# Four changes of order in a gated cross-attention and mixture-of-experts kernel

### What does this kernel compute?

```python
def attention(x, mem):            # 4 batches, 512 queries, 512 keys, 256 wide, 16 heads of 16
    kv = (mem @ W_kv).reshape(B, 512, 2, 16, 16)
    k, v = kv[:, :, 0], kv[:, :, 1]
    q = x @ W_q
    out = softmax(q k^T * 16 ** -0.5) v          # per head
    return out @ W_proj + b_proj

def ffn(x):                       # 8 experts, two chosen per token, and one shared expert
    w, idx = softmax(top_k(x @ gate_w.T, 2))
    y = sum over the two chosen e of w_e * (silu(x @ wg[e].T) * (x @ wu[e].T)) @ w_down[e].T
    return y + (silu(x @ sg_gate.T) * (x @ sg_up.T)) @ sg_down.T

x = x + tanh(g_xattn) * attention(layernorm(x), ctx)
x = x + tanh(g_ffn) * ffn(layernorm(x))
```

### What does the change do?

Four places change, all of them only in the order of instructions, with one new semaphore. At the start, the value weights are loaded ahead of tile 0 of x on the same issuing engine, and VectorE takes the statistics of tiles 1, 2 and 3 ahead of tile 0. Before slot 0, one tile of batch 3's value projection moves ahead of the first pair of unit 1's maxima, and each later piece of filling work moves one place likewise. In the last slot, one residual goes ahead of the previous unit's output steps on VectorE. After the last slot, the turns of batches 2 and 3 move behind and into parts of the shared expert's up projection, the router moves behind them, and on ScalarE the copy of batch 2's turned rows moves behind two activations.

```diff
--- before.py
+++ after.py
@@ -323,6 +323,7 @@
 
         x_in = [sem(f"x_in{b}") for b in range(B)]
         ctx_in = [sem(f"ctx_in{b}") for b in range(B)]
+        first_x_in = sem("first_x_in")
         first_ctx_in = [sem(f"first_ctx_in{c}") for c in range(DC)]
         wk_in = [sem(f"wk_in{c}") for c in range(DC)]
         wv_in, wq_in, warm_set = sem("wv_in"), sem("wq_in"), sem("warm_set")
@@ -416,8 +417,8 @@
 
             for c in range(DC):
                 sp.dma_start(ctx_sb[:, c, 0:T], ctxT[c * P:(c + 1) * P, 0:T]).then_inc(first_ctx_in[c], 16)
-            sp.dma_start(x_sb[:, 0:1, :], x_dram[:, 0:1, :]).then_inc(x_in[0], 16)
             sp.dma_start(wkv_sb[:, :, D:2 * D], w_kv.rearrange("(c p) n -> p c n", p=P)[:, :, D:2 * D]).then_inc(wv_in, 16)
+            sp.dma_start(x_sb[:, 0:1, :], x_dram[:, 0:1, :]).then_inc(first_x_in, 16)
             for b in range(1, B):
                 load_ctx(b)
                 sp.dma_start(x_sb[:, b * TB:(b + 1) * TB, :], x_dram[:, b * TB:(b + 1) * TB, :]).then_inc(x_in[b], 16)
@@ -820,7 +821,6 @@
 
             copy_rowsT(1)
             rstd_of(3)
-            copy_rowsT(2)
             def shared_silu(i, f):
                 act.wait_ge(sh_up_ps, FC * i + f + 1)
 
@@ -830,6 +830,7 @@
 
             shared_silu(0, 0)
             shared_silu(0, 1)
+            copy_rowsT(2)
             copy_rowsT(3)
             act.wait_ge(logitT_ps, 1)
             nc.scalar.copy(logitsT, bank(LOGIT_T_BANK)).then_inc(logitT_sb, 1)
@@ -903,8 +904,11 @@
             nc.vector.memset(gate_sb[:, :, :], 0.0).then_inc(gate_zero, 1)
             nc.vector.memset(eps_sb[:, :], EPS)
 
-            def ln_stats(b, n):
-                for t in range(b * TB, (b + 1) * TB):
+            def ln_stats(b, n, tiles=None, ahead_of_last=lambda: None):
+                tiles = tiles or range(b * TB, (b + 1) * TB)
+                for t in tiles:
+                    if t == tiles[-1]:
+                        ahead_of_last()
                     last = nc.vector.bn_stats(stats[:, t, :], x_sb[:, t, :])
                 last.then_inc(stat_done, 1)
                 dve.wait_ge(stat_done, n)
@@ -964,8 +968,8 @@
             nc.vector.tensor_copy(same_e_bf[:, :], same_e[:, :])
             nc.vector.tensor_copy(before_tile[:, :, :],
                                   same_e[:, :].unsqueeze(1).to_broadcast([P, NT, E])).then_inc(route, 1)
-            dve.wait_ge(x_in[0], 16 * 2)
-            ln_stats(0, 1)
+            dve.wait_ge(x_in[0], 16)
+            ln_stats(0, 1, tiles=(1, 2, 3, 0), ahead_of_last=lambda: dve.wait_ge(first_x_in, 16))
             ln_apply(0, 1)
             resid_part(1, 0)
             dve.wait_ge(x_in[1], 16)
@@ -1044,12 +1048,14 @@
                 ln_stats(b, B + b + 1)
 
             for i, u in enumerate((UNITS - 2, UNITS - 1)):
+                if i:
+                    residual(len(PROJECT_AT[0]))
                 take_out(u - 1)
                 invert_sums(u - 1)
                 put_beside(u - 1)
                 if u % 2 == 0:
                     turn_back(u - 1)
-                for n in range(len(PROJECT_AT[i])):
+                for n in range(i, len(PROJECT_AT[i])):
                     t = i * len(PROJECT_AT[0]) + n
                     residual(t)
                     if t % TB == TB - 1:
@@ -1496,14 +1502,17 @@
             turn_xn(3)
             project_v(3, (0,))
             turn_max(0, 0)
-            for p in range(TB):
-                if p:
-                    project_v(3, (p,))
-                first_pair(1, p)
+            project_v(3, (1,))
+            first_pair(1, 0)
+            project_v(3, (2,))
+            first_pair(1, 1)
+            project_v(3, (3,))
+            first_pair(1, 2)
+            first_pair(1, 3)
+            project_q(3, 0, (0,))
             first_pair(1, 4)
-            project_q(3, 0, (0,))
+            project_q(3, 0, (1,))
             first_pair(1, 5)
-            project_q(3, 0, (1,))
             project_q(3, 1, (0,))
             first_pair(1, 6)
             project_q(3, 1, (1,))
@@ -1626,16 +1635,12 @@
                     last.then_inc(sh_y_ps, 1)
 
             turn_rows(1)
-            turn_rows(2)
             pe.wait_ge(x1_done, NT)
             shared_up(0, 1, True)
-            turn_rows(3)
-
-            def route_all():
-                for b in range(B):
-                    router(b)
-
-            shared_up(0, 2, True, between=route_all)
+            turn_rows(2)
+            shared_up(0, 2, True, between=lambda: turn_rows(3))
+            for b in range(B):
+                router(b)
             turn_logits()
 
             def count_chosen():
```

### Where does the old version spend its time?

One profiled execution on the slowest core, in us unless ns is written; L12 is line 12 of the kernel. 1 busy time (PEld: TensorE's weight loads), 2 busy tenths in 40 slices (PEclk: granted clock), 3 DMA queues, 4 the chain that ended last, 5 costly groups with the idle time before them and its releaser, 6 DMA issues.

```text
span 485.4 us, 7714 instructions
## 1 busy us (share of the span) xinstructions
PE 474.2 (98%) x2765; PEld 283.8 (58%) x2765; DVE 303.9 (63%) x565; ACT 260.7 (54%) x418; POOL 193.8 (40%) x224
## 2 busy tenths in 40 slices
PE   8999999999999999999998999999999999999995
PEld 5655423333233323334555565689799799799994
DVE  2676779999999999997564589532333333323332
ACT  2677187777777777776645400305445346344440
POOL 2730177872221111111330024513556747757433
PEclk9999999999999999999999999999999999999999
DMA  7733508766763566211122001323434434544324
GB/s 247 238 101 103 149 6 231 219 174 184 212 159 87 159 170 173 66 36 51 38 86 88 1 1 44 100 75 78 60 49 65 78 53 68 76 67 67 45 31 45
DMA packets 36789, 48.30 MB, mean 100 GB/s; under 512 B 6288, under 2 KB 29968, under 8 KB 36752
## 3 DMA queue, kind: packets, MB, share of 16 engines
q1 hardware_dynamic: 22112, 26.43, 19.4%
q0 software_dynamic: 7344, 9.84, 13.4%
q10 hardware_dynamic: 7296, 11.54, 7.3%
HBM read 30.16 MB, written 14.29 MB: 92 GB/s over the span
## 4 chain that ended last, share of the span: by engine, by line
PE 94%; DVE 2%; DMA 2%; ACT 1%; issue 0%; POOL 0%; SPq 0%; POOLq 0%
PE ps L1317 73%; PE ps L1409 13%; PE ps L1701 2%; DMA wkv_sb<-in_w_kv 2%; PE ps L1712 2%; PE ps L1734 1%; PE ps L1539 1%; PE ps L1561 1%; PE ps L1333 1%; DVE neg_max L957 0%; DVE unit_region L1131 0%; PE ps L1401 0%; PE ps L1588 0%; ACT ctx_region L783 0%; POOL out L675 0%
## 5 line engine op out<-in xcount | busy, mean ns | idle before, releaser
L783 ACT ACTIVATE ctx_region<-ps 128x512 f32<-128x512 f32 x256 | 140.8, 594 | 51.9 <-PE ps L1317 51.8
L957 DVE TENSOR_REDUCE neg_max<-ps 128x2 f32<-128x1024 f32 x128 | 151.0, 1209 | 21.3 <-PE ps L1317 19.3
L1317 PE MATMUL ps<-unit_region 96*128 96x512 bf16 (+1 forms) x512 | 128.7, 380 | 1.0 <-ACT ctx_region L783 0.5
L1317 PEld LDWEIGHTS ps<-unit_region 96*128 96x128 bf16 (+1 forms) x512 | 45.0, 98 | 101.3 <-ACT ctx_region L783 45.6
L1317 PE MATMUL ps<-unit_region,ctx_region 128*128 128x128 f32 (+1 forms) x824 | 97.4, 274 | 0.0
L1317 PEld LDWEIGHTS ps<-unit_region,ctx_region 128*128 128x128 f32 (+1 forms) x824 | 94.3, 188 | 0.7 <-DVE x_sb L1105 0.3
L675 POOL DMA_INDIRECT out<-unit_region x39 | 61.3, 1572 | 53.8 <-DMA out<-unit_region 30.9
L1317 PE MATMUL ps<-dn_region,unit_region 128*128 (+1 forms) x294 | 70.0, 381 | 0.0
L871 ACT COPY ctx_region<-up_region 128x1536 f32 x33 | 48.5, 1472 | 35.1 <-PE ps L1317 27.5
L1274 DVE TENSOR_TENSOR unit_region<-unit_region,ps 128x384 f32<-128x384 f32 x35 | 19.4, 555 | 71.2 <-ACT unit_region L888 60.5
L1317 PEld LDWEIGHTS ps<-dn_region,unit_region 128*128 128x128 f32 x294 | 53.2, 190 | 8.4 <-issue 2.8
(11 more groups left out here) (206 smaller groups left out, 467.5 us busy)
## 6 DMA issues: line engine op xcount, KB each, us to landing
up_region<-in_w_upT ACTq DMA_DIRECT2D x9, 768.0 KB, 4.5
qk_parts<-up_region SPq DMA_DIRECT2D x24, 192.0 KB, 3.0
unit_region<-qk_parts SPq DMA_DIRECT2D x24, 192.0 KB, 4.0
dn_region<-in_w_downT ACTq DMA_DIRECT2D x9, 384.0 KB, 5.4
unit_region<-up_region SPq DMA_DIRECT2D x48, 64.0 KB, 2.6
unit_region<-qk_parts SPq DMA_DIRECT2D x24, 128.0 KB, 4.1
x_rows<-rows SPq DMA_DIRECT2D x4, 512.0 KB, 2.9
out<-x_sb SPq DMA_DIRECT2D x4, 512.0 KB
```

The source lines that it names most:

```text
L783: nc.scalar.activation(probs[:, k % 8, :], bank(SCORE_HOME[u, k]), ACT.Exp).then_inc(exp_done, 1)
L957: nc.vector.tensor_reduce(neg_max[:, s, 2 * p:2 * p + 2], bank(2 * (p % 2), 2), AX.X, ALU.max, negate=True).then_inc(max_done, 1)
L1317: return nc.tensor.matmul(o_, w, m, start=start, stop=stop)
```

### What were the times without the change?

| what | value |
|---|---|
| median of 3 runs (lowest, highest) | 486.96 us (486.75, 487.53) |
| the profiled execution's own time, and its span | 487.09 us, 485.4 us |
| PE busy | 474.2 us, 98% |
| DVE busy | 303.9 us, 63% |
| ACT busy | 260.7 us, 54% |
| POOL busy | 193.8 us, 40% |
| granted TensorE clock, mean | 0.999 |
| share of PE in the chain that ended last | 94% |

### What was predicted before the run?

TensorE was taken to bound the kernel, with no work added or removed, so closed gaps sum: 0.4 + 0.4 + 0.25 + 0.6 = 1.65 us, from 486.96 to 485.3 us, range 484.6 to 486.5 us.

### What happened to the run time?

Change in run time: -0.29%.

The changed kernel takes 485.62 us (median of 8 runs, 485.09 to 486.49) against 486.98 us for the kernel before (median of 8 runs). The ratio is 0.9971, 95% interval 0.9961 to 0.9980: 0.29% or 1.36 us faster. The profiled execution of after is its fastest, with a time of 485.09 us and a span of 483.3 us, so its trace shows about half a microsecond more than the median gained.

A forecast was written before the change was run, and what follows sets the result against it.

The forecast's parts named there:

- TensorE sets the end: Whole kernel: TensorE makes up 94% of the chain that ended last; all that follows a closed gap moves with it.
- The start: Start: value weights ahead of tile 0 of x land about 0.5 us earlier, cutting TensorE's 0.77 us wait; 0.4 us gained.
- under half a microsecond of room: Start: the slack the normalised rows of x have before their turn, when tile 0 lands later.
- the strongest way to a slower kernel: Start: tile 0 lands over 1 us later, first turns slip and slot 0 waits for its maxima rows; about 488.0 us.
- The maxima: Before slot 0: a value tile fills the 0.39 us wait for ScalarE's copy of the turned maxima; 0.4 us earlier.
- The residual: Last slot: the projection's 0.45 us wait for a residual closes, but GpSimd's rows let only some 0.25 us pass.
- The turns: After the last slot: 1.25 us between turns of batches 1 and 2 closes, logits wait for ScalarE's 0.58 us copy; net 0.6 us.

### Why was the prediction right, and in which term it wasn't?

The main cause of the 1.36 us is three closed gaps on TensorE, each of which the rest of the kernel let through to the end: the wait for the turned maxima before slot 0, the wait for a residual in the last slot, and the wait between the turns of batches 1 and 2. With these three alone and the start left as before, the kernel took 485.35 us against 486.95 us, a gain of 1.60 us; the whole change took 485.62 us. I forecast 485.3 us with a range of 484.6 to 486.5.

**TensorE sets the end.** I said that it bounds the kernel and that what closes on it moves all that follows. In the traces of the two kernels the start gained 0.25 us, the stretch ahead of slot 0 0.55, the last slot 0.41 and the stretch with the turns 0.72 us, together 1.93 us, and the last expert matmuls began 1.93 us earlier.

**The start, forecast 0.4 us: nothing by the medians.** This is the step that failed. I counted the 0.77 us for which TensorE waited for the value weights as mostly recoverable, with "under half a microsecond of room" for the rows of x. With the start changed alone the kernel took 487.08 us against 486.95 us, ratio 0.9996 (0.9987 to 1.0005), which is from 0.63 us faster to 0.24 us slower.

Two chains run side by side to the second key projection. One is the weights' chain: value weights, value projection, first turn. There the forecast was more than met: I had the weights land some 0.5 us earlier, and they landed 2.5 us earlier (issued at 2.19 us and there 8.2 us later before, issued at 1.72 and there 6.2 us later in the changed kernel), so their wait was gone. The other is x's chain: the statistics of x, the square root, the rows, and then the residual of the keys, which the second key projection needs too. I had looked at the rows only and left out that residual. From the start of the statistics to the second key projection this chain took 5.12 us in the changed kernel (9.40 to 14.52), 5.12 us with the start alone (9.76 to 14.88), and 5.13 us where x was there only at 11.21 us (11.23 to 16.36); that last kernel took 489.14 us.

In the kernel before, the statistics began at 9.06 us. Their chain would have allowed the projection at 9.06 + 5.12 = 14.18 us, so with x on time 0.67 of the 0.77 us were there to win in that execution. But x came later: the statistics began at 9.40 and 9.76 us in the two profiled executions with the new order. And what came later was not the part that I had priced. Tile 0 landed some 2.1 us later than before (7.1 us, then 9.2 us), but still ahead of tiles 1 to 3 in both executions. The statistics waited for those three tiles, which are issued by ScalarE and whose place nobody had changed.

I also read the gap from one execution. With the order of before, five profiled executions show these starts:

| kernel | wait for the value weights | statistics of x | second key projection |
|---|---|---|---|
| before | 0.77 | 9.06 | 14.85 |
| residual alone moved | 0.54 | 9.03 | 14.32 |
| turns alone moved | 0.71 | 9.21 | 14.75 |
| maxima alone moved | 0.48 | 8.80 | 14.49 |
| all three moved | none | 9.11 | 14.32 |

Less the 5.12 us of x's chain, that leaves room of 0.67, 0.17, 0.42, 0.57 and 0.09 us, on average an estimated 0.38 us, while the statistics began 0.54 us later in the mean of the two executions with the new order (9.58 for 9.04). So on average no room is left over, which fits the medians. Two executions are few, and why tiles 1 to 3 came later stays open. The 0.25 us that the pair of traces shows at the start is within this spread.

I had named a late x as the strongest way to a slower kernel, at about 488.0 us. With tile 0 of x issued by ScalarE that came about: the statistics began at 11.23 us, 2.17 us later than before, and the executions took 488.1 to 490.4 us. Slot 0 still didn't wait for its maxima rows there; the loss stood at the first turn, with a wait of 1.79 us.

**The maxima, forecast 0.4 us: 0.55 us.** The mechanism was right, a value tile in the wait of 0.39 us for ScalarE's copy. The term was undersized by 0.16 us, because I took the idle time shown for the whole cost of the wait. The turned maxima's matmul is shown as 0.27 us long, but when work follows, the next matmul starts 0.11 us after it. Before, the next one started 0.66 us after it, and 0.66 - 0.11 is 0.55. With this part alone the kernel took 486.17 us against 486.85 us.

**The residual, forecast 0.25 us: 0.41 us.** The wait for GpSimd's rows came as forecast, and it capped the gain: the projection came 0.61 us earlier within the slot (1.05 us after the start of the matmuls ahead of it before, 0.44 us now; the 0.45 us shown as idle and the same 0.16 us), and the turn of batch 0's rows ended only 0.41 us earlier. I sized the room from the start of the turn's weight load before (242.12) to the end of GpSimd's rows (241.82). But that load ran ahead of its matmul, which started at 242.34, 0.52 us after GpSimd's end. In the changed kernel load and matmul both start at 241.08, 0.06 us after GpSimd's end (241.02), so the turn's matmuls had 0.46 us to give, not 0.30. The Trainium skill, in "TensorE: Matmul & The Clock Gate", section "Step-by-step: what each phase is for", says that TensorE can pull a weight load ahead of matmuls in flight; the traces agree, with 0.22 us between load and matmul before and none after. With the residual moved alone the kernel took 486.48 us against 486.95 us.

**The turns, forecast 0.6 us: 0.72 us.** The 1.25 us wait between the turns of batches 1 and 2 closed, and the new one for ScalarE's copy of the logits came, at 0.71 us. The idle times alone would give 0.54 us. From start to start it is more. Before, the second turn started 2.29 us after the first (257.29 and 259.58), for 0.87 us of work, so 1.42 us were lost. Now the turn of the logits starts 2.66 us after the router (265.67 and 268.33), for 1.89 us of work, so 0.77 us are lost. The difference is 0.65 us; the remaining 0.07 us lie in small steps of the matmuls around them. The choice of experts on VectorE moved with the turn of the logits: 5.20 us from one to TensorE's count before and with this part alone. With the turns moved alone the kernel took 486.25 us against 486.95 us.

Two errors met in the sum: 0.4 us too much for the start, and 0.43 us too little for the other three (1.68 us by their stretches, 1.25 us forecast). That the total came so close is in part luck. The gain of the whole change by the medians, 1.36 us, is 0.3 us less than the three stretches. Its interval of 1.0 to 1.9 us contains the 1.60 us that the three parts give with the start left as before, and whether the start costs a little or the difference is chance stays open.

### What carries over to other kernels?

When a load is put ahead of another, work out both chains to the point where they meet, with everything that each holds, and count only what is left of the gap there. Read such a gap from several executions: here the wait for the weights was anything from nothing to 0.77 us, and the point where the chains meet moved by half a microsecond. Small gaps on the engine that bounds a kernel add up when each is filled with work that was waiting anyway, but look for the next releaser behind each, as with GpSimd's rows here. On TensorE, size a gap from the start of one matmul to the start of the next, less the step that the same two take without a wait; the idle time shown was 0.16 us short of that. And compare kernels between two events that both have.

### What did the runs show of the hardware that was not expected?

A transfer of 128 KB had a far larger price than its bytes. At the 247 GB/s of the first slice of the kernel before, its bytes are an estimated 131,072 / 247,000 = 0.53 us. In the kernel before it stood ahead of the value weights on SyncE's list. The lists of transfers issued in the first 16 us give the size and the time from issue to landing, first for the kernel before, then for the changed one:

```profile
wkv_sb<-in_w_kv SPq DMA_DIRECT2D x1, 256.0 KB, 8.2
...
x_sb<-in_x SPq DMA_DIRECT2D x1, 128.0 KB, 5.4
```

```profile
wkv_sb<-in_w_kv SPq DMA_DIRECT2D x1, 256.0 KB, 6.2
...
x_sb<-in_x SPq DMA_DIRECT2D x1, 128.0 KB, 7.0
```

The weights, issued 0.47 us earlier, landed 2.5 us earlier, and tile 0 of x, issued 0.47 us later, landed 2.1 us later.

On ScalarE's list the same transfer was put ahead of the three other tiles. Against the kernel with the start alone changed, they landed at 11.21 instead of 9.73 us, 1.48 us later: 0.48 us because they were issued later (2.22 instead of 1.74), and 1.0 us because they took longer, 8.99 instead of 8.00 us from issue to landing. In the same edit the transfers behind the value weights were issued some 0.5 us earlier on SyncE's list (the context of batch 1 at 2.20 for 2.71), so both lists had more ahead of, or beside, the tiles. How much each did wasn't taken apart. The Trainium skill, in "DMA: Bandwidth & Descriptors", section "Queues, rings and completion order", says that each DMA engine takes turns between the queues that have work for it, packet by packet. With this it fits that the value weights on SyncE's list took 6.0 us for 6.1 us while the tiles on ScalarE's list were held up; no run here shows the turns themselves.
